# A two-layer graph kernel: scratch tables start at multiples of 64 bytes, and index copies run one block behind in place of two

### Which function is being tuned?

```python
x = layernorm(x + relu(segment_sum((x @ W0)[src] * weight[:, None], dst) + b0))
# then three hops with the same edges, without weights:
h = x
for i in range(3):
    h = h * out_norm[:, None]            # degree of each node as a source, clipped to 1, to the power -1/2
    h = segment_sum(h[src], dst)
    h = (h * in_norm[:, None]) @ W1[i] + b1[i]
    if i < 2:
        h = relu(h)
out = layernorm(x + h)
```

### What was edited?

`in_hp` moves its counter up to the next multiple of LINE, 32 elements of two bytes, before it places a table. `atab` then starts at element 12,576, and the tables behind the first few move by up to some hundred elements. BEHIND becomes 1: after the evacuation of block b the indices of block b - 1 are copied, and only those of block 3 wait for the next unit's first evacuation.

```diff
-BEHIND = 2
+BEHIND = 1
+LINE = 32
...
         def in_hp(shape, dt):

+            at[0] = -(-at[0] // LINE) * LINE
             size = 1
             for n in shape[1:]:
                 size *= n
```

### Where does the old version spend its time?

One profiled execution on the slowest core, in us unless ns is written; L12 is line 12 of the kernel. 1 busy time (PEld: TensorE's weight loads), 2 busy tenths in 40 slices (PEclk: granted clock), 3 DMA queues, 4 the chain that ended last, 5 costly groups with the idle time before them and its releaser, 6 DMA issues.

```text
span 1075.5 us, 21140 instructions
## 1 busy us (share of the span) xinstructions
PE 920.1 (86%) x6329; PEld 650.1 (60%) x6388; DVE 639.2 (59%) x2671; ACT 266.1 (25%) x602; POOL 744.0 (69%) x774
## 2 busy tenths in 40 slices
PE   0688888888888887998889999998899978999985
PEld 0577777777677776976664445565444655444553
DVE  6778787787877877679684222375122365121578
ACT  8333333333333332123342000243000244000001
POOL 6376767767667677777744777775777775777774
PEclk9999999999999999999789999999999998999999
DMA  5133333333323333356565555665555575655676
GB/s 166 41 94 93 96 95 90 95 93 94 96 83 102 93 94 96 103 151 205 178 186 188 157 155 156 175 202 159 157 156 160 169 221 173 191 159 158 184 231 193
DMA packets 68968, 152.87 MB, mean 142 GB/s; under 512 B 15110, under 2 KB 38896, under 8 KB 68898
## 3 DMA queue, kind: packets, MB, share of 16 engines
q0 software_dynamic: 41616, 121.49, 40.1%
q1 hardware_dynamic: 27282, 30.49, 8.5%
HBM read 130.69 MB, written 21.23 MB: 141 GB/s over the span
## 4 chain that ended last, share of the span: by engine, by line
PE 32%; POOL 18%; DVE 17%; issue 12%; DVEq 9%; DMA 7%; ACT 3%; ACTq 0%
POOL rows L584 16%; DVEq L919 7%; PE psG L1332 7%; DMA rows<-hp_d,src 6%; PE psW L1452 5%; PE psA L1452 4%; PE psA L1351 4%; DVE hp L996 3%; ACT hp L624 2%; POOL rows L569 2%; PE psA L1323 2%; PE psW L1366 2%; DVE hp L993 2%; DVE A L939 2%; PE psG L1366 2%
## 5 line engine op out<-in xcount | busy, mean ns | idle before, releaser
L584 POOL DMA_INDIRECT rows<-hp_d,src x357 | 346.9, 972 | 142.5 <-issue 102.0
L536 POOL DMA_INDIRECT rows<-x_in,stage x296 | 291.5, 985 | 138.9 <-issue 72.0
L1452 PE MATMUL psA<-A,hp 128*128 128x512 bf16 x863 | 203.0, 379 | 2.1 <-issue 0.2
L624 ACT CAST hp<-psA 128x800 bf16<-128x800 f32 x140 | 115.6, 826 | 268.0 <-PE psA L1323 152.7
L1332 PEld LDWEIGHTS psG<-hp,rows 128*128 128x128 f32 x592 | 137.9, 331 | 59.3 <-DVE acc L930 52.8
L1332 PE MATMUL psG<-hp,rows 128*128 128x32 f32 (+1 forms) x592 | 135.9, 395 | 28.2 <-DVE acc L930 28.2
L1332 PEld LDWEIGHTS psW<-hp,rows 128*128 128x128 f32 x592 | 143.6, 334 | 12.8 <-issue 12.8
L1452 PEld LDWEIGHTS psA<-A,hp 128*128 128x128 bf16 x900 | 82.2, 98 | 86.5 <-DVE hp L1120 0.4
L1332 PE MATMUL psW<-hp,rows 128*128 128x32 f32 (+1 forms) x592 | 130.5, 386 | 0.0
L1351 PE MATMUL psA<-W,acc 128*128 128x256 f32 x392 | 116.1, 424 | 10.8 <-DVE acc L1256 3.6
L1224 DVE TENSOR_TENSOR acc<-acc,psG 128x128 f32 x90 | 26.0, 289 | 158.5 <-PE psG L1428 152.9
(11 more groups left out here) (185 smaller groups left out, 1104.0 us busy)
## 6 DMA issues: line engine op xcount, KB each, us to landing
hp_d<-hp SPq DMA_DIRECT2D x75, 192.0 KB, 2.8
rows<-hp_d,src POOLq DMA_INDIRECT x357
rows<-x_in,stage POOLq DMA_INDIRECT x296, 2.8
x_d<-ring SPq DMA_DIRECT2D x25, 128.0 KB
ring<-x_d SPq DMA_DIRECT2D x25, 128.0 KB, 3.6
ring<-x_in SPq DMA_DIRECT2D x24, 128.0 KB, 3.4
out<-ring SPq DMA_DIRECT2D x24, 128.0 KB, 2.5
rows<-x_in,src POOLq DMA_INDIRECT x95, 2.9
```

Source lines behind the costliest of these rows:

```text
L536: pool.indirect_dma_start(row_slot(p, k), None, x, bass.IndirectOffsetOnAxis(ap=stage[:, at:at + 1], axis=0)).then_inc(S[0]["landed"][p][b ...
L584: pool.indirect_dma_start(rows[:, row_of(n, k), :], None, hp_d[(f - 1) % 2], bass.IndirectOffsetOnAxis(ap=column, axis=0)).then_inc(r["lan ...
L624: nc.scalar.copy(share_a[:, slot:slot + BC, :], build_bank(b)).then_inc(s_evac, 1)
L1452: last = mm(psD(g, h), hp[:, t, part, h * P:(h + 1) * P], A[:, t, g * GC:(g + 1) * GC], start=t == 0 and part == 0, stop=t == NT - 1 and p ...
```

### What were the times without the change?

| | |
|---|---|
| median of 3 runs | 1081.5 us (1080.71 to 1088.04) |
| the profiled execution | 1077.29 us |
| its span in the profile | 1075.5 us |
| TensorE (PE) busy | 920.1 us, 86% of the span |
| VectorE (DVE) busy | 639.2 us, 59% |
| GpSimd (POOL) busy | 744.0 us, 69% |
| ScalarE (ACT) busy | 266.1 us, 25% |

### Faster or slower?

New time over old: 0.9747, so faster.

The changed kernel took 1055.06 us (median of 4 runs, 1054.57 to 1056.48) against 1082.04 for the kernel before on the same occasions. The ratio is 0.9747, with a 95% interval of 0.9713 to 0.9781. The forecast was 1049.8 in a range of 1040 to 1060; the way was right, and the gain of 27 us is 5 us short of the 31.7. The profiled execution of the changed kernel took 1056.48 us.

The account below looks back on a forecast made before the run. VectorE's 11.2 us unit bounds the kernel to about 434 us, then GpSimd. GpSimd's path, 38.4 + 280 x 1.284 + 3.8 + 1.4 = 403.1 instead of 434.84, takes 31.7 off 1081.5: 1049.8 us, range 1040 to 1060.

Parts of the forecast that it names:

- the 31.7: Start of the first late gather: forecast at 403.1 instead of 434.84 us, 31.7 us less, with everything behind it shifted whole.
- VectorE's unit, with its loads, was the limit of the loop: First loop: VectorE back to back, 11.2 us a unit including a register load of 1.85 us; GpSimd needs 10.3.
- The start of the table, not the count of words, makes the load long: Loads from atab: aligned start cuts 1.85 to 0.56 us, saving 1.29 on each of 35; rival, always slow, 0.10.
- The objection to the line of 64 bytes: Loads from atab: begin 32 bytes apart, so only every second could cross a 64-byte line, yet all are long.
- GpSimd is next: First loop: with VectorE's unit at 9.9 us, GpSimd's 10.3 us a unit becomes the limit.
- VectorE's path ends at 389.7: VectorE's path to the first late gather: 434.84 - 35 x 1.29 = 389.7 us, before GpSimd's 403.1.
- The index copies cost nothing and bring 2.3 us at the start: ScalarE's index copies one block behind: no evacuation delayed; GpSimd's first loop gather at 38.4 us, 2.3 sooner.
- The stall of 1.4 us that stays at block 3 of unit 2: GpSimd early in the loop: last block's copy awaits the next unit's first evacuation; gather at 47.6, GpSimd ready at 46.1.
- 3.8 us of small hitches stay: GpSimd's idle time before the loop gathers: 212 pieces of 0.318 us each, of which 3.8 us of hitches were kept.
- 280 gathers at 1.284 us with their step: GpSimd's loop path: each gather 0.984 us plus 0.30 before the next, taken as unchanged.
- rival (3): GpSimd's loop gathers stretch beside a denser VectorE: loses from 1.40 us per issue; at 1.5 us, 1110 us; chance 0.03.
- TensorE takes over at 10.5 us a unit: First loop: TensorE's 9.7 us busy plus 0.80 wait for VectorE's additions; 24 us less, 1057.7 us; chance 0.12.

Follow-up runs that it names:

- the aligned run alone: The changed kernel with BEHIND back at 2, so tables aligned and index copies as before: 1056.26 us, ratio 0.9783.
- the load left long: The changed kernel with LINE = 1, so tables not aligned but index copies one block behind: 1079.7 us, ratio 0.9988.
- 0.5 us taken off VectorE elsewhere: The changed kernel with LINE = 1 (tables not aligned) and the window one-hots' weight multiplications moved from VectorE to ScalarE: 1062.66 us, ratio 0.9829.

### Why was the prediction right?

- *VectorE's unit, with its loads, was the limit of the loop*: right; shown by the aligned run alone (1056.26), by the load left long (1079.7) and by 0.5 us taken off VectorE elsewhere (1062.66).
- *The start of the table, not the count of words, makes the load long*: right. The estimate of 0.56 us was 0.597 on the chip, between the bounds of 0.344 and 0.69. The objection to the line of 64 bytes holds too: a start at 16 past a multiple of 64 is as good. The rule of the Trainium skill that spoke against the change ("Runtime: NRT & Kernel Launch", section "Instruction fetch mechanics", about 200 ns per register, also in bulk) agrees with the unaligned loads, 0.23 us a word, and not with the aligned ones: 597 ns for eight words, 347 for four.
- *GpSimd is next*: right. Behind the stall at 47.19 it runs without a hole, the share product that the first late gather also needs is there 10 us early, and what lengthens or shortens its gathers moves the first late gather.
- *VectorE's path ends at 389.7*: it ended at 399.2, 9.5 us later. Some 5 us of that are its unit of 10.06 us where the prediction had 9.9; the rest was not followed up. The 13 us between the two paths covered it.
- *The index copies cost nothing and bring 2.3 us at the start*: 2.8 us at the start, of which some part is the run's own (in other kernels with one behind it began between 36.8 and 38.0). No evacuation waited for them: the two copies that waited for a share product came behind the last evacuation, at 392.21 and 398.51. As a part of the gain they can't be told from nothing: the 0.7 us between one and two behind. The stalls in each unit, which I took off together with the copies, go by the faster VectorE alone.
- *The stall of 1.4 us that stays at block 3 of unit 2*: 1.77.
- *3.8 us of small hitches stay*: wrong, about 1.2 us were left; idle time fell by 30.9 us where the sum had 30.1 less 1.4.
- *280 gathers at 1.284 us with their step*: the mis-sized term. The gather went from 984 to 1015 ns, 8.8 us in all, which is more than the gap of 6.1 us between the forecast first late gather (403.1) and the measured 409.2; the missing hitches gave part of it back. The prediction had the mechanism as its rival (3), with the point of loss at 1.40 us a gather and its step; it came to 1.32. I had held against it that gathers took 0.94 us beside a VectorE 90% busy in the late part: those are other operations, and that row says nothing about the loop's. The range of 1040 to 1060 held the result, but it had been drawn for shorter gathers on one side and a fall of TensorE's clock or TensorE as the limit on the other; that it had room for longer gathers was luck.
- *TensorE takes over at 10.5 us a unit*: no; its wait for VectorE's first additions shrank from 28.2 us in 35 waits to 13.2 in 25, and the share product of unit 35 came 10 us before it was needed.
```profile
PE psG L1332 <- DVE acc L930: 28.2, 35, 1.3
```
```profile
PE psG L1334 <- DVE acc L932: 13.2, 25, 1.3
```

### What carries over to other kernels?

A load of several words into registers should start at a multiple of 16 bytes (shown here for eight words and VectorE): look at the sequencer's rows of the source view, for no engine counts this time as busy, and it sits at the head of every unit. When one engine in a loop is shortened, count the next path to the same event; 44 us of VectorE's time (35 x 1.254) came out as 26, because GpSimd's unit was only 8% shorter and its gathers got longer. And don't take the duration of a gather as a constant when what runs beside it changes: here it rose by 31 ns, and 280 of them took back 8.8 us of the gain.

### What did the runs show of the hardware that I had not expected?

- Eight words load in 596 to 597 ns (median) from a start 0, 16, 32 or 48 bytes past a multiple of 64, at 48 across a boundary of 64, and in 1851 ns from 8 bytes past a multiple of 16; four words in 347.
- GpSimd's gathers of the same 128 rows took from 964 to 1027 ns on average, with what VectorE does beside them, and 942 to 956 each where it did nothing. The Trainium skill's page "SBUF — State Buffer", section "Who interferes with whom", has GpSimd blocked for the whole of a VectorE instruction that got hold of the pair of ports they share first (in VectorE's two-port modes). Gathers that shorten when VectorE's work goes agree with it; the port itself is not seen in these runs.
- The 0.30 us between two gathers isn't lost to GpSimd: memsets of 0.2 us ran in it at nearly no cost.
